# Three small attentions: key blocks padded to 128 rows, evictions split evenly, and the masked product written back into PSUM

**Trace summary.** How to read it: one execution, slowest core, us unless ns; L and a number is a source line. 1 busy time by engine, 2 the same in 40 slices (tenths; PEclk the granted TensorE clock), 3 DMA queues, 4 the chain that set the end, 5 groups by cost and what they waited for, 6 DMA issues and landing times.

```text
span 2082.3 us, 41274 instructions
## 1 busy us (share of the span) xinstructions
PE 1930.8 (93%) x13220; PEld 1636.5 (79%) x13220; DVE 1427.7 (69%) x3922; ACT 1321.5 (63%) x3622; POOL 654.3 (31%) x776
## 2 busy tenths in 40 slices
PE   4999999998779999997999998899999979999988
PEld 3766656565578998986999997779999968999977
DVE  2767798889546666666666665766666666666655
ACT  2988888878536666664666665366666646666642
POOL 1122233323313333341433332133433414333311
PEclk7999999988889999999999999999999999999999
DMA  5521132423010010010100100100010000100000
GB/s 148 157 72 56 54 117 73 124 69 107 1 59 21 22 33 28 20 35 7 41 21 20 38 23 6 59 21 22 21 40 20 21 21 28 35 20 22 24 1 21
DMA packets 70223, 89.94 MB, mean 43 GB/s; under 512 B 6578, under 2 KB 64578, under 8 KB 68547
## 3 DMA queue, kind: packets, MB, share of 16 engines
q1 hardware_dynamic: 70082, 88.20, 14.3%
HBM read 74.54 MB, written 13.63 MB: 42 GB/s over the span
## 4 chain that ended last, share of the span: by engine, by line
PE 60%; DVE 7%; ACT 3%; issue 1%; POOL 0%; ACTq 0%
PE PS L1430 17%; PE PS L1446 9%; PE PS L1459 9%; PE PS L1370 8%; PE PS L1344 8%; PE PS L1359 4%; PE PS L1535 2%; PE PS L1417 1%; DVE vr_lo L1872 1%; ACT vr_hi L1588 1%; DVE gb_lo L1990 1%; DVE gb_hi L2001 1%; PE PS L1464 0%; DVE kf L1818 0%; DVE nmaxb L1905 0%
## 5 line engine op out<-in xcount | busy, mean ns | idle before, releaser
L1609 ACT ACTIVATE shared<-PS,nmaxb 128x257 f32<-128x257 f32 x512 | 238.6, 473 | 79.9 <-DVE nmaxb L1905 79.8
L703 ACT ACTIVATE pr<-sm,nmax 128x256 f32<-128x256 f32 x512 | 253.9, 500 | 37.6 <-DVE nmax L1017 36.8
L1738 POOL TENSOR_TENSOR shared<-shared,rsb 128x512 f32<-128x512 f32 x256 | 266.8, 1042 | 0.1
L1736 POOL TENSOR_TENSOR p_key<-shared,rsb 128x2 f32 (+1 forms) x256 | 49.4, 193 | 628.5 <-DVE rsb L1910 628.5
L1596 ACT ACTIVATE pT_hi<-PS 128x512 fp32r<-128x512 f32 x256 | 153.3, 599 | 146.2 <-PE PS L1359 144.9
L588 PE MATMUL PS<-ident,pr 128*128 128x128 f32 x1024 | 183.2, 306 | 15.7 <-ACT pr L703 14.3
L1883 DVE TENSOR_TENSOR pT_lo<-PS,pT_hi 128x512 fp32r<-128x512 f32 x256 | 174.9, 683 | 21.8 <-ACT pT_hi L1596 21.8
L1905 DVE TENSOR_REDUCE nmaxb<-PS 128x2 f32<-128x514 f32 x256 | 174.8, 683 | 0.1
L575 PE MATMUL PS<-st 32*128 32x256 f32 (+1 forms) x512 | 136.1, 348 | 35.5 <-DMA st<-scr 17.4
L1446 PE MATMUL PS<-pT_hi,vr_hi 128*128 128x256 f32 x512 | 156.1, 305 | 14.0 <-DVE vr_lo L1872 8.8
L588 PEld LDWEIGHTS PS<-ident,pr 128*128 128x128 f32 x1024 | 117.1, 150 | 59.4 <-ACT pr L703 33.3
(11 more groups left out here) (254 smaller groups left out, 6137.0 us busy)
## 6 DMA issues: line engine op xcount, KB each, us to landing
st<-scr SPq DMA_DIRECT2D x72, 256.0 KB, 3.3
scr<-qk SPq DMA_DIRECT2D x96, 128.0 KB, 2.4
stage_k<-in_wk SPq DMA_DIRECT2D x32, 256.0 KB, 3.4
stage_q<-in_wq SPq DMA_DIRECT2D x32, 256.0 KB, 4.1
stage_v<-in_wv SPq DMA_DIRECT2D x32, 256.0 KB, 4.3
stage_o<-in_wo SPq DMA_DIRECT2D x32, 256.0 KB, 2.7
st<-scr SPq DMA_DIRECT2D x48, 128.0 KB, 3.6
mst<-in_w SPq DMA_DIRECT2D x4, 1024.0 KB, 6.2
```

Of the source, the lines that this page charges most:

```text
L703: e = nc.scalar.activation(pr[:, i % 4, qt * S:(qt + 1) * S], sm[:, i % 3, qt * S:(qt + 1) * S], ACT.Exp, bias=nmax[:, i % 4, qt:qt + 1], ...
L1609: e = nc.scalar.activation(pb[:, sl, qt, 0:S + 1], PS[:, 2 * (s % 2) + qt, 0:S + 1], ACT.Exp, bias=nmaxb[:, sl, qt:qt + 1], accum_out=sumb ...
L1738: nc.gpsimd.tensor_tensor(pb[:, sl, :, 0:S], pb[:, sl, :, 0:S], rsb[:, sl, :].unsqueeze(2).to_broadcast([P, 2, S]), ALU.mult).then_inc(nor ...
```

**Old kernel.**

| what | value |
|---|---|
| time, median of 3 | 2077.55 us (2076.92 to 2083.19) |
| the profiled execution | 2084.09 us, span 2082.3 us |
| busy over the span | PE 93%, PEld 79%, DVE 69%, ACT 63%, POOL 31% |
| units of a = 0 and of a = 1, 2 | scores first at 38.5 us, last at 533.9 us |
| stretch 200 to 300 us | PE 92.96, DVE 78.41, ACT 84.85 us busy, clock 0.95 |
| stretch 400 to 500 us | PE 91.97, DVE 87.90, ACT 83.04 us busy, clock 0.85 |
| stretch 700 to 800 us (the large heads) | PE 99.48 us busy, clock 1.00 |

**Reference program.**

```python
# L0: 32 query heads of width 8, 8 key heads shared by 4 query heads each; additive mask
scores = jnp.einsum('bkgld,bksd->bkgls', q, k) * scale
scores = scores + encoder_attention_mask[:, :, None, :, :]
attn = jax.nn.softmax(scores, axis=-1)
out = jnp.einsum('bkgls,bksd->bkgld', attn, v)

# L1, twice (self, then cross): 16 heads of width 16; the mask multiplies the scores
scores = jnp.einsum('bhqd,bhkd->bhqk', q, k) / jnp.sqrt(jnp.float32(HD))
scores = scores * mask - 10000.0 * (1.0 - mask)
probs = jax.nn.softmax(scores, axis=-1)
return jnp.einsum('bhqk,bhkd->bhqd', probs, v)
```

**Change tried.** Keys and queries no longer share a stack. The keys of a head block lie in their own block, k_pad, with zeros in all other rows (one memset at the start), and the matmul contracts all 128 rows of q_st against it: the zeros cancel the other heads. There are four key blocks, taken in turn; a block is filled by four DMAs and the queries of a group by four more, in place of five DMAs for a whole stack. A block at a = 0 is used again by the next group, at a = 1 and 2 by the group after the next. At a = 0 VectorE copies every second unit out of PSUM instead of three of eight. At a = 1 and 2 the product with the mask goes back into the bank of the scores, smul is gone, and the scores of unit s wait for the maxima of unit s - 2 (max_done) instead of its product (mul_done).

```diff
--- before.py
+++ after.py
@@ -152,6 +152,21 @@
 
     def end_of(a, b):
         return LASTU[a, b, 1]
+
+    def key_block(gi, j):
+        return j if gi < GI[1, 0, 0] else 2 * j + gi % 2
+
+    KEY_USES = [(gi, j) for gi, x in enumerate(GROUPS) for j in range(GS[x[0]])]
+
+    def key_use(gi, j):
+        k = KEY_USES.index((gi, j))
+        return sum(key_block(*x) == key_block(gi, j) for x in KEY_USES[:k + 1])
+
+    def key_last(gi, j):
+
+        k = KEY_USES.index((gi, j))
+        users = [x for x in KEY_USES[:k] if key_block(*x) == key_block(gi, j)]
+        return max(i for i, u in enumerate(UNITS) if (GI[u[0:3]], u[3]) == users[-1]) if users else -1
 
     small = ExitStack()
     wo_hi = sbt(small, "wo_hi", [P, DT, D], F32R)
@@ -206,10 +221,10 @@
     mw2l = sbt(small, "mw2l", [P, FT, D], F32R)
 
     scope = ExitStack()
-    st = sbt(scope, "st", [P, NS, 2, 4, S], F32R)
+    k_pad = sbt(scope, "k_pad", [P, 4, 4, S], F32R)
+    q_st = sbt(scope, "q_st", [P, NS, 4, S], F32R)
     v_win = sbt(scope, "v_win", [P, B, 2, 528])
     sm = sbt(scope, "sm", [P, 3, BANK])
-    smul = sbt(scope, "smul", [P, 2, BANK])
     pr = sbt(scope, "pr", [P, 4, BANK])
     pt = sbt(scope, "pt", [P, 8, BANK])
     scope.close()
@@ -226,7 +241,9 @@
     rows_ld = sem("rows_ld")
     mask_ld = [sem(f"mask_ld{i}") for i in range(2)]
     scr_st = [[sem(f"scr_st{b}_{m}") for m in range(2)] for b in range(B)]
-    stack_ld = [sem(f"stack_ld{i}") for i in range(NS)]
+    qst_ld = [sem(f"qst_ld{i}") for i in range(NS)]
+    kst_ld = [sem(f"kst_ld{i}") for i in range(4)]
+    k_zero = sem("k_zero")
     ones_ready = sem("ones_ready")
     dbv_ready = sem("dbv_ready")
     win_zero = sem("win_zero")
@@ -265,7 +282,7 @@
     sg_ready = sem("sg_ready")
 
     def evac_on_v(u):
-        return u < U0 and u % 8 in (0, 3, 6)
+        return u < U0 and u % 2 == 0
 
     def n_v(u):
         return sum(evac_on_v(i) for i in range(u + 1))
@@ -374,23 +391,35 @@
                 if a:
                     for m in range(2):
                         gp = GI[a - 1, b, m]
-                        sp.wait_ge(stack_ld[gp % NS], 80 * (gp // NS + 1))
+                        sp.wait_ge(qst_ld[gp % NS], 64 * (gp // NS + 1))
+                        for j in range(GS[a - 1]):
+                            sp.wait_ge(kst_ld[key_block(gp, j)], 64 * key_use(gp, j))
                 for m in range(2):
                     for g in range(4):
                         sp.dma_start(scr[b, m, :, :, g, :],
                                      qk[32 * g:32 * g + 32, :, m, :].bitcast(F32)).then_inc(scr_st[b][m], 16)
 
-            def stacks(gi):
+            def query_rows(gi):
                 a, b, m = GROUPS[gi]
                 if gi >= NS:
                     sp.wait_ge(score_done, LASTU[GROUPS[gi - NS]] + 1)
                 sp.wait_ge(scr_st[b][m], 64 * (a + 1))
-                for part, kinds in ((0, slice(0, 2)), (1, slice(0, 4, 3)), (3, slice(2, 4))):
-                    sp.dma_start(st[part:P:4, gi % NS].bitcast(F32),
-                                 scr[b, m, :, kinds]).then_inc(stack_ld[gi % NS], 16)
-                for x, kd in ((0, 2), (1, 1)):
-                    sp.dma_start(st[2:P:4, gi % NS, x].bitcast(F32),
-                                 scr[b, m, :, kd]).then_inc(stack_ld[gi % NS], 16)
+                for part in range(4):
+                    sp.dma_start(q_st[part:P:4, gi % NS].bitcast(F32),
+                                 scr[b, m, :, 0 if part < 2 else 2]).then_inc(qst_ld[gi % NS], 16)
+
+            def key_rows(gi, j):
+                a, b, m = GROUPS[gi]
+                blk, hd = key_block(gi, j), HDS[a]
+                if key_use(gi, j) > 1:
+                    sp.wait_ge(score_done, key_last(gi, j) + 1)
+                else:
+                    sp.wait_ge(k_zero, 1)
+                sp.wait_ge(scr_st[b][m], 64 * (a + 1))
+                r0 = 4 * hd * j
+                for part in range(4):
+                    sp.dma_start(k_pad[r0 + part:r0 + 4 * hd:4, blk].bitcast(F32),
+                                 scr[b, m, hd * j:hd * (j + 1), 1 + 2 * (part % 2)]).then_inc(kst_ld[blk], 16)
 
             def few_rows():
                 sp.dma_start(bo_rows[:], io["sbo"].rearrange("(o a) d -> o a d", o=1).to_broadcast([P, 3, D])).then_inc(rows_ld, 16)
@@ -416,14 +445,18 @@
             table += [(end_of(1, b) + 32, "spill", 2, b) for b in range(B)]
             table += [(end_of(*divmod(k - 2, B)) + 2, "mask", k) for k in range(2, 12)]
             for gi, x in enumerate(GROUPS):
+                there = [t for t in table if t[1:4] == ("spill", x[0], x[1])][0][0] + 0.1 * (1 + x[2])
                 free = LASTU[GROUPS[gi - NS]] + 1 if gi >= NS else -1
-                there = [t for t in table if t[1:4] == ("spill", x[0], x[1])][0][0]
-                table.append((max(free, there + 0.1 * (1 + x[2])), "stack", gi))
+                table.append((max(free, there), "queries", gi))
+                for j in range(GS[x[0]]):
+                    table.append((max(key_last(gi, j) + 1, there + 0.01 * (1 + j)), "keys", gi, j))
             for row in sorted(table, key=lambda r: r[0]):
                 if row[1] == "spill":
                     spill(row[2], row[3])
-                elif row[1] == "stack":
-                    stacks(row[2])
+                elif row[1] == "queries":
+                    query_rows(row[2])
+                elif row[1] == "keys":
+                    key_rows(row[2], row[3])
                 elif row[1] == "mask":
                     masks(row[2])
                 elif row[1] == "rows":
@@ -563,17 +596,15 @@
                     a, b, m, j, g = UNITS[s]
                     gi = GI[a, b, m]
                     if j == 0 and g == 0:
-                        t.wait_ge(stack_ld[gi % NS], 80 * (gi // NS + 1))
+                        t.wait_ge(qst_ld[gi % NS], 64 * (gi // NS + 1))
+                    blk = key_block(gi, j)
+                    if g == 0:
+                        t.wait_ge(kst_ld[blk], 64 * key_use(gi, j))
                     if s >= 2:
-                        if s - 2 < U0:
-                            t.wait_ge(max_done, s - 1)
-                        else:
-                            t.wait_ge(mul_done, s - 1 - U0)
-                    kr = 4 * HDS[a]
-                    rows = slice(kr * j, kr * (j + 1))
+                        t.wait_ge(max_done, s - 1)
                     for qt in range(2):
-                        mm = nc.tensor.matmul(PS[:, s % 2, qt * S:(qt + 1) * S], st[rows, gi % NS, 0, g, qt * P:(qt + 1) * P],
-                                              st[rows, gi % NS, 1, g, :], start=True, stop=True)
+                        mm = nc.tensor.matmul(PS[:, s % 2, qt * S:(qt + 1) * S], q_st[:, gi % NS, g, qt * P:(qt + 1) * P],
+                                              k_pad[:, blk, g, :], start=True, stop=True)
                     mm.then_inc(score_done, 1)
                 i = s - LT
                 if 0 <= i < U:
@@ -800,6 +831,7 @@
                 g.wait_ge(sl_xn, 2 * (LN_N[a, b, w] + 1))
                 bias_rows(a + 1, b)
 
+            nc.gpsimd.memset(k_pad[:].bitcast(F32), 0.0).then_inc(k_zero, 1)
             for b in range(B):
                 nc.gpsimd.memset(v_win[:, b], 0.0).then_inc(win_zero, 1)
                 if b == 0:
@@ -1012,9 +1044,8 @@
                     k = 4 * a + b
                     for qt in range(2):
                         c = slice(qt * S, (qt + 1) * S)
-                        in0 = PS[:, i % 2, c] if a == 0 else smul[:, i % 2, c]
                         add = mask if a == 0 else mask_add
-                        x = nc.vector.tensor_tensor_reduce(sm[:, i % 3, c], in0, add[:, k % 2, qt, :], -1.0, 3.0e38,
+                        x = nc.vector.tensor_tensor_reduce(sm[:, i % 3, c], PS[:, i % 2, c], add[:, k % 2, qt, :], -1.0, 3.0e38,
                                                            ALU.add, ALU.min, nmax[:, i % 4, qt:qt + 1])
                     x.then_inc(max_done, 1)
                 if U0 <= s < U:
@@ -1022,9 +1053,7 @@
                     k = 4 * a + b
                     v.wait_ge(score_done, s + 1)
                     v.wait_ge(mask_ld[k % 2], 16 * (k // 2 + 1))
-                    if s >= U0 + 2:
-                        v.wait_ge(max_done, s - 1)
-                    nc.vector.tensor_tensor(smul[:, s % 2, :], PS[:, s % 2, :],
+                    nc.vector.tensor_tensor(PS[:, s % 2, :], PS[:, s % 2, :],
                                             mask[:, k % 2].rearrange("p r n -> p (r n)"), ALU.mult).then_inc(mul_done, 1)
                 if s - 3 in FIN_AT:
                     x = FIN_AT[s - 3]
```

**Forecast.** The prediction took VectorE as the bound at a = 1 and 2, and TensorE as binding more than ScalarE at a = 0. Its terms, 18 + 2 - 2 = 18 us off, gave 2059 us, range 2036 to 2080 us.

**Effect.** New time over old: 0.9753, so faster.

| | before | after |
|---|---|---|
| time, median | 2077.24 us (4 runs, 2076.46 to 2083.19) | 2026.11 us (4 runs, 2025.1 to 2031.69) |
| ratio | 1 | 0.9753 (95% interval 0.9728 to 0.9779) |
| span of the profiled execution | 2082.3 us | 2023.5 us |
| a = 0: first scores to first masked product | 38.5 to 261.3, 222.8 us | 37.7 to 238.4, 200.7 us |
| a = 1 and 2: from there to the last turning | to 541.3, 280.0 us | to 484.1, 245.7 us |

What follows compares the result with a forecast made beforehand.

Steps and rivals of the forecast that it cites:

- The term of the sum that was mis-sized: Score matmuls with padded keys: number of matmuls and their columns unchanged, so 0 us given; clock may move either way.
- That VectorE bounds a = 1 and 2: At a = 1 and 2: VectorE, busy 87.9 of 100 us, is the bound; TensorE's 92.0 holds slack.
- 379 forecast: Custom operation at a = 1 and 2: VectorE time falls from 503 to 379 ns with scores in PSUM.
- the 18 that were let through: At a = 1 and 2: of 32 us VectorE time saved, about 18 us reach the end; ScalarE and TensorE close behind.
- At most 2 us were given to the even split: At a = 0: 16 more copies on VectorE take about 9 us off ScalarE, but TensorE binds more; 2 us gained at most.
- The feared loss: Scores wait for maxima of unit s - 2, VectorE for scores: 0.3 us net a unit, adding 20 us, giving 2098 us.
- The 2 us for a later start: Kernel start: eight small DMAs instead of five before the first scores, some 2 us longer.

**Why the prediction was wrong.**

**The main cause is the number of rows that the score matmuls contract, which the prediction priced at nothing.** It argued that padding the keys with zeros leaves the number of matmuls and their columns alone. It does, and still it is what makes the kernel faster: with the kernel after changed back in this one thing, its score matmuls contracting 32 or 64 rows of the same tiles, the time went from 2026 to 2082 us, which is the kernel before (ratio 1.0022, interval 0.9989 to 1.0054). The padded keys alone, put into the kernel before, brought 2051 us against 2081 us beside it. The term of the sum that was mis-sized is this one: 0 us forecast, 30 us measured alone, and 56 us in the company of the other two parts. The 56 us hold a rest that was not taken apart: with partial rows, the new key blocks and transfers and the even copies together stood 13 us above the kernel before with the product in PSUM alone (2082.16 against 2069.45 us).

**Part of it is the change between partial and full rows.** At full clock, a score pair on 32 rows and the turning on 128 rows behind it take 1.01 us of TensorE from start to start (1.02 us with 64 rows), with all on 128 rows 0.67 us. Both gaps grow: from the scores to the turning 0.43 us in place of 0.32, from the turning to the next scores 0.58 in place of 0.35. The weight load for the turning starts 0.42 us after that of the scores (85.68 and 86.10 us) in the kernel before and 0.25 us after it (85.22 and 85.47 us) in the kernel after, so the loads come closer together with full rows. A small matmul of 8 columns ahead of each unit's scores cost 26.5 us more over 256 units when it contracted 32 rows (2064.91 us) than when it contracted 128 (2038.43 us), at the same mean clock (0.973 and 0.972). The Trainium skill, page "TensorEngine Tiling (Array Packing)", section "Key Properties", says that changing the tiling mode, and not just the tile, drains TensorE; the starts in these traces agree, with about 0.23 us for there and back beside the small matmul. The drain itself can't be seen in them, since the ends of matmuls are modelled.

**Part of the rest goes with the clock, and why the clock rose is not shown.** Between 100 and 500 us the granted clock stood at 0.85 to 0.95 before, at 0.97 to 0.98 after, and at 0.86 to 0.94 with partial rows put back; these are mixtures of the levels 1.2 and 2.4 GHz. Over ten runs of the kernel with partial rows the time followed the mean clock, 11 us for each 0.01, which carried on to the clock of the kernel after makes 21 of the 56 us between the two. By the slopes of three other kernels with partial rows (7, 12 and 14 us for each 0.01) it would be 14 to 29 us. All of this is correlation, carried on beyond its runs. The small matmul on 32 rows, with its changes of mode but its scores on 128 rows, left the mean clock where it was, so the changes of mode alone don't lower it. That it is the few rows at work in the scores fits the mean clocks and was only argued; by stretches it is less clear, for the padded keys alone ran at 0.90 from 400 to 500 us with full rows, and the product alone at 0.97 from 300 to 400 us with 64 rows.

**That VectorE bounds a = 1 and 2 was right only for a kernel with the padded keys.** The prediction read TensorE's 92 of 100 us as slack and slow clock and took VectorE as the bound. The custom operation did become as cheap as it said: 385 ns in place of 503, with 379 forecast. The price was right, though not because a read from SBUF is slow as such: beside no GpSimd work the operation takes 0.42 us from either memory, and the mean of before came from some operations that ran beside a two-operand operation of GpSimd and took up to 4.77 us (rows in the last section). But the product in PSUM alone gave 12 us (2069.45 against 2081.23 us), less than the 18 that were let through, since TensorE stood in the way. With the padded keys in place it is worth about 22 us: a = 1 and 2 took 267.9 us with the padded keys alone and 245.7 us with all three parts, and these two kernels differ there in the product alone (one profile each). The two parts help each other: at a = 1 and 2 the keys took off 12.1 us, the product 13.2 us, and all three parts 34.3 us.

**The copies were judged rightly for the kernel before.** At most 2 us were given to the even split at a = 0, because TensorE bound there; alone it measured 1.0005 (0.9980 to 1.0030). With the padded keys, which had taken TensorE out of the way, a = 0 took 205.8 us without the even split and 200.7 us with it, in one profile each; that is too little to show a gain.

**The feared loss existed but was small.** The forecast's strongest way to the other side was that scores now wait for the maxima of two units earlier, and VectorE then for the scores; it was priced at 20 us of net loss. In the kernel before with this part alone, VectorE's waits for scores before the product grew from 18.5 to 30.4 us, and in the kernel after with partial rows they were 38.2 us. With full rows they grew too, from 7.6 us with the padded keys alone to 12.8 us with all three parts, but stayed below those of before. The 2 us for a later start are neither shown nor refuted: the first scores come at 37.7 us, before at 38.5, but over the profiles of all kernels with the new transfers at 37.6 to 40.8 us, of those with the old at 37.0 to 38.5.

**What to carry to other kernels.**

TensorE's busy time isn't fixed by the number of matmuls and their columns: take the starts of two neighbouring instructions in a stretch at full clock, and look for gaps where the contracted rows change. Where matmuls on 32 or 64 rows stand one pair at a time between matmuls on 128 rows, padding with zeros to 128 rows cost no TensorE time here and saved 0.34 us a round of two score matmuls and four behind them, at full clock. Price together the parts of a change that free different engines: the padded keys brought 30 us alone and 56 us with the rest, the product in PSUM 13 us alone and 22 us with the rest (at a = 1 and 2).

**What the runs showed of the hardware.**

- Going from full to partial rows and back cost TensorE 0.34 us at full clock around a score pair (256 columns each, 32 or 64 rows) and 0.23 us around a single matmul of 8 columns on 32 rows.
- The round with partial rows took 1.01 us at full clock and 1.76 us at the lower one (0.50).
- The kernel with partial-row scores spread more from run to run: 2071.44 to 2097.87 us (ten runs) against 2025.1 to 2031.69 us (four) with full rows, in step with the mean clock (correlation -0.96).
- The custom operation on VectorE with both operands in SBUF took 0.42 us beside no GpSimd work, and also beside GpSimd's TENSOR_SCALAR of L782, which reads SBUF itself. Beside GpSimd's TENSOR_TENSOR operations (such as L775, L821 and L861) it took up to 4.77 us: in the rows below each long one ends 0.29 us after the GpSimd operation that was under way when it started. In the kernel before, from the timeline:

```profile
400.33 1.21 POOL L782 TENSOR_SCALAR xn<-X,moments,rstd 128x256 f32<-128x256 f32 x1
...
400.86 0.42 DVE L1017 CUSTOM_DVE_ANT_0 sm<-smul,mask_add 128x256 f32<-128x256 f32 x1
...
401.62 1.27 POOL L775 TENSOR_TENSOR X<-X,bo_rows 128x512 f32<-128x512 f32 x1
...
402.40 0.78 DVE L1017 CUSTOM_DVE_ANT_0 sm<-smul,mask_add 128x256 f32<-128x256 f32 x1
...
402.85 0.90 POOL L821 TENSOR_TENSOR o_t<-of_sb,o_t 128x256 fp32r<-128x256 f32 x1
...
403.11 0.93 DVE L1017 CUSTOM_DVE_ANT_0 sm<-smul,mask_add 128x256 f32<-128x256 f32 x1
...
524.67 4.73 POOL L861 TENSOR_TENSOR mw2l<-mws,mw2h 128x2048 fp32r<-128x2048 f32 x1
...
524.92 4.77 DVE L1017 CUSTOM_DVE_ANT_0 sm<-smul,mask_add 128x256 f32<-128x256 f32 x1
```

With one operand in PSUM the mean is 422 ns over the stretch from 320 to 490 us of the kernel after. The Trainium skill, page "SBUF — State Buffer", section "Who interferes with whom", says that a VectorE instruction with two SBUF inputs contends with GpSimd instructions that read SBUF. The traces agree for GpSimd's TENSOR_TENSOR operations, 539 against 422 ns on the mean; they don't for the TENSOR_SCALAR of L782, beside which the operation kept its 0.42 us.
